# A batch's last norm shared by two engines, the exponentials in the other order, and three top-value steps one slot later

**Profile.** How to read it: one execution, slowest core, us unless ns; L and a number is a source line. 1 busy time by engine, 2 the same in 40 slices (tenths; PEclk the granted TensorE clock), 3 DMA queues, 4 the chain that set the end, 5 groups by cost and what they waited for, 6 DMA issues and landing times.

```text
span 518.1 us, 10381 instructions
## 1 busy us (share of the span) xinstructions
PE 507.3 (98%) x3372; PEld 457.0 (88%) x3372; DVE 354.8 (68%) x1025; ACT 308.4 (60%) x746; POOL 340.7 (66%) x396
## 2 busy tenths in 40 slices
PE   8999999999999999999999999999999999999995
PEld 6899899999999999999988988888788888888894
DVE  2678878889888887888896548564534444444466
ACT  5887778778777777786767554673223333322234
POOL 6866768778677887766769555988736464633324
PEclk9999999999999999999999999999999999999998
DMA  7742121133222211221210152342053333112012
GB/s 216 220 137 61 33 84 53 52 92 102 75 68 65 72 41 54 74 60 52 63 32 11 33 197 90 111 135 83 6 178 118 120 95 121 62 62 62 30 52 84
DMA packets 27382, 43.47 MB, mean 84 GB/s; under 512 B 4160, under 2 KB 11968, under 8 KB 27328
## 3 DMA queue, kind: packets, MB, share of 16 engines
q1 hardware_dynamic: 27328, 42.79, 27.4%
HBM read 41.60 MB, written 1.18 MB: 83 GB/s over the span
## 4 chain that ended last, share of the span: by engine, by line
PE 79%; POOL 8%; DVE 7%; issue 3%; ACT 2%; ACTq 0%; POOLq 0%; DVEq 0%
PE bank_f L1271 11%; PE bank_f L1273 11%; PE bank_f L1272 11%; PE bank_s L1271 5%; PE bank_a L1271 5%; PE bank_a L1273 5%; PE bank_a L1272 5%; PE bank_s L1273 4%; PE bank_s L1272 4%; PE bank_t L1405 3%; PE bank_z L1273 3%; PE bank_z L1272 3%; PE bank_z L1271 2%; PE bank_s L1392 2%; POOL wf_lo L580 2%
## 5 line engine op out<-in xcount | busy, mean ns | idle before, releaser
L730 POOL TENSOR_TENSOR silu_c<-silu_g,cw 128x512 f32<-128x512 f32 (+1 forms) x52 | 64.6, 1243 | 83.3 <-ACT silu_g L927 48.8
L974 DVE TENSOR_TENSOR h_lo<-h_sb,h_hi 128x512 fp32r<-128x512 f32 (+1 forms) x52 | 57.0, 1095 | 70.0 <-ACT h_hi L935 69.9
L596 POOL TENSOR_SCALAR probs_n<-probs,inv_sum,zero 128x128 f32<-128x128 f32 (+1 forms) x128 | 63.9, 509 | 54.0 <-DVE inv_sum L1013 52.5
L807 ACT ACTIVATE probs<-s_neg,row_min 128x128 f32<-128x128 f32 (+1 forms) x128 | 57.0, 447 | 43.9 <-DVE row_min L1007 43.9
L974 DVE TENSOR_TENSOR qk<-bank_f,qk 128x512 fp32r<-128x512 f32 x64 | 44.1, 690 | 12.4 <-ACT qk L776 12.4
L580 POOL TENSOR_TENSOR wf_lo<-wf_raw,wf_hi 128x768 fp32r<-128x768 f32 x24 | 47.9, 1995 | 1.3 <-DVE xs L1079 1.0
L776 ACT ACTIVATE qk<-bank_f 128x512 fp32r<-128x512 f32 x64 | 37.5, 586 | 18.8 <-PE bank_f L1273 18.6
L927 ACT ACTIVATE silu_g<-bank_s 128x512 f32<-128x512 f32 (+1 forms) x26 | 14.6, 563 | 52.3 <-PE bank_s L1273 52.3
L927 ACT ACTIVATE silu_g<-bank_f 128x512 f32<-128x512 f32 (+1 forms) x26 | 14.6, 563 | 47.9 <-PE bank_f L1273 47.9
L580 POOL TENSOR_TENSOR v_lo<-v_raw,v_hi 128x512 fp32r<-128x512 f32 x32 | 42.3, 1321 | 1.0 <-ACT v_hi L788 1.0
L935 ACT ACTIVATE h_hi<-h_sb 128x512 fp32r<-128x512 f32 (+1 forms) x52 | 30.8, 593 | 17.7 <-DVE h_sb L1224 17.7
(11 more groups left out here) (239 smaller groups left out, 1872.7 us busy)
## 6 DMA issues: line engine op xcount, KB each, us to landing
wf_raw<-w_ffn SPq DMA_DIRECT2D x24, 384.0 KB, 3.9
cw<-combine_dram SPq DMA_DIRECT2D x29, 192.0 KB, 2.9
raw_b<-w_qk SPq DMA_DIRECT2D x16, 256.0 KB, 2.8
raw_v<-w_v SPq DMA_DIRECT2D x16, 256.0 KB, 2.6
raw_o<-w_o SPq DMA_DIRECT2D x32, 128.0 KB, 2.2
raw_a<-w_qk SPq DMA_DIRECT2D x15, 256.0 KB, 2.6
cw<-combine_dram SPq DMA_DIRECT2D x30, 128.0 KB, 2.9
cw<-combine_dram SPq DMA_DIRECT2D x33, 64.0 KB, 2.6
```

What stands on the lines that cost most here:

```text
L596: pool.tensor_scalar(dst[:, part], probs[:, part], inv_sum[:, j:j + 1], zero[:, 0:1], ALU.mult, ALU.add).then_inc(norm_done, 1)
L730: pool.tensor_tensor(silu_c[n % 2][:, part], silu_g[n % 2][:, part], cw[n % CW_BUFS][:, part], ALU.mult).then_inc(silu_c_done, 1)
L807: act.activation(probs[:, part], s_neg[:, part], ACT.Exp, bias=row_min[:, j:j + 1], scale=-1.0, accum_out=row_sum[:, j:j + 1]).then_inc(ex ...
L974: return dve.tensor_tensor(dst, src, hi.bitcast(F32), ALU.subtract)
```

**Starting point.**

- median of 3 runs: 520.05 us (519.73 to 520.6)
- the profiled execution: 519.89 us
- its span: 518.1 us
- PE busy: 507.3 us, 98% of the span
- DVE busy: 354.8 us, 68%
- POOL busy: 340.7 us, 66%
- ACT busy: 308.4 us, 60%
- granted PE clock, mean: 0.997
- share of the chain that ended last: PE 79%, POOL 8%, DVE 7%, issue 3%, ACT 2%

**Reference program.**

```python
x = _layernorm(x + attn(x))                # 16 heads of 128, causal softmax
x = _layernorm(x + xattn(ctx_512, x))      # adjacency of the context
x = _layernorm(x + ffn(x))                 # 32 experts of width 96, 8 of them weighted

# xattn: similarity of context tokens, the top 76 of each row of 256 kept
sim = jnp.einsum('bhnd,bhmd->bnm', Q, K) / (sqrt(d) * H)
threshold = jax.lax.top_k(sim, 76)[0][:, :, -1:]
A = sigmoid(sim) * (sim >= threshold)
A = (A + jnp.swapaxes(A, -1, -2)) * 0.5
out = (1 - g) * adj_raw + g * A            # adj_raw is x, g = sigmoid(gamma_raw)
```

**Change tried.** It has three parts. The three top-value steps that DVE did in slot 56 are done in slot 57. ScalarE takes the exponentials of a slot's second tile as soon as that tile's minima are there, then those of the first tile; before, it waited for both and took the first tile first. In the last norm of batch 2, ScalarE does tile 4 and GpSimd tile 5 (behind its two tiles of batch 0); before, ScalarE did both. The stores' waits are counted accordingly.

```diff
-TOPK_OF_SLOT.update({35: 0, 36: 3, 42: 0, 43: 0, 45: 2, 46: 2})
+TOPK_OF_SLOT.update({56: 0, 57: 3, 35: 0, 36: 3, 42: 0, 43: 0, 45: 2, 46: 2})
...
             for b in (1, 0, 2):
-                sp.wait_ge(y_done[b], 1)
+                sp.wait_ge(y_done[b], 1 if b == 1 else 2)
...
             pool.wait_ge(h_lo_done, NBLOCKS)
-            for t in (0, 1):
-                ins = pool.tensor_scalar(xs[:, t, :], xs[:, t, :], mv[:, t, 0:1], rstd[:, t:t + 1], ALU.subtract, ALU.mult)
-            ins.then_inc(y_done[0], 1)
+            for t in (0, 1, 5):
+                if t == 5:
+                    pool.wait_ge(rstd_done[2], 2)
+                pool.tensor_scalar(xs[:, t, :], xs[:, t, :], mv[:, t, 0:1], rstd[:, t:t + 1], ALU.subtract, ALU.mult).then_inc(y_done[t // 2], 1)
...
             def exponent(n):
-                act.wait_ge(masked, 2 * n + 2)
                 wait(act, norm_done, 2 * n)
-                for j, part in enumerate((slice(0, P), slice(P, 3 * P))):
+                for j, part in ((1, slice(P, 3 * P)), (0, slice(0, P))):
+                    act.wait_ge(masked, 2 * n + (2, 1)[j])
                     act.activation(probs[:, part], s_neg[:, part], ACT.Exp, bias=row_min[:, j:j + 1], scale=-1.0,
                                    accum_out=row_sum[:, j:j + 1]).then_inc(exp_done, 1)
...
             def last_norm(b):
                 act.wait_ge(shift_done[2], b)
-                for t in (2 * b, 2 * b + 1):
+                for t in (2 * b, 2 * b + 1)[:2 if b in FIRST else 1]:
                     ins = act.activation(xs[:, t, :], xs[:, t, :], ACT.Identity, bias=shift[:, t:t + 1], scale=rstd[:, t:t + 1])
                 ins.then_inc(y_done[b], 1)
```

**Estimate beforehand.** The prediction took TensorE to bound the kernel through slots and blocks, and the last norms and their stores to set the end. It summed 520.05 - 0.64 = 519.4, said 519.5 us as some may come back, range 518.9 to 520.2.

**Outcome.** New time over old: 0.9977, so close to no change.

The kernel takes 519.13 us (median of 20 runs, 518.54 to 519.83); the kernel before, run beside it, 520.34 us (median of 20, 519.64 to 520.8). The ratio is 0.9977 with a 95% interval of 0.9971 to 0.9984, so the change is worth 1.2 us, between 0.8 and 1.5.

A forecast was written before the change was run, and what follows sets the result against it.

The forecast's parts named there:

- The two waits: Near slot 56, TensorE waits twice for normalised probabilities; each costs about 0.32 us, both 0.64, and both should go.
- The first wait's working: Slot 56's reciprocal runs at 270.44 behind two top-value steps, its sums there about 0.8 us earlier; GpSimd starts that much sooner.
- GpSimd's row of work: GpSimd, busy without a gap from slot 56's normalising to the second transposes, moves up by about 0.8 us.
- the second wait: TensorE's wait at the second transposes, about 0.32 us, should go as GpSimd's work moves up.
- the steps, at two waits and 0.64 us: Moving the top-value steps from slot 56 to 57 removes both TensorE waits for normalised probabilities, 0.64 us together.
- the next tight wait: Some of the 0.64 us may come back there, so 519.5 us was said instead of 519.4.
- the exponentials' order: Shortens each slot's latency by perhaps 0.2 us, but no other slot waits for it: no further gain.
- The tail: GpSimd's tile takes 1.22 us, ending near 514.8 as ScalarE's pair did (514.83): no gain, perhaps 0.1 us lost.
- The starting point: The time of the kernel before, 520.05 us, from which the forecast took off 0.64 us.
- The strongest way to the other side: Slot 57's steps delay the next projection's low part and a bank, GpSimd's tile ends late: 520.5 us; slower by over 0.2%: 0.06.

**Why the prediction was right, and what it mis-sized.**

**The main cause.** The change gained 1.2 us, and most of it comes from the three top-value steps that VectorE no longer does in slot 56. Two of them stood in front of that slot's reciprocal, so GpSimd began to normalise late and ran late for 15 us, and TensorE waited for it at three places. Moving only the steps made the kernel 0.94 us faster (519.37 against 520.31 us), and the profiles, compared by the starts of the same matmuls, show 1.04 us, of which 0.36, 0.39 and 0.26 lie at those places; for the whole change they show 1.21. Leaving the steps in slot 56 and only putting the reciprocal ahead of them gave 1.27 us (ratio 0.9978, 0.9968 to 0.9988), which the times do not tell from the whole change, and 0.83 us in the profiles. So most of it hung on the place of one 0.16 us instruction in VectorE's queue. The new order of the exponentials gives the rest, 0.17 us in the profiles of the whole change.

**The two waits.** Right in cause and size: the prediction put 0.32 us on each of two waits of TensorE for normalised probabilities, from the gap of 0.56 us ahead of the transposes where neighbours have 0.24. After the change both gaps are 0.23 us. With what follows them, since three transposes that don't wait are also 0.06 us shorter, each was worth 0.38 us.

**The first wait's working.** The prediction read that slot 56's sums were there about 0.8 us before the reciprocal. They were there 1.28 us before it (ScalarE's last read of them ends at 269.16, the reciprocal starts at 270.44); 0.86 us is what the steps took of that, and 0.86 us is by how much the reciprocal came earlier once TensorE's own shift of 0.18 us is taken off. The size was right, the reading was not. It also left out that GpSimd's normalising was itself longer:

```profile
270.70 1.21 POOL L596 TENSOR_SCALAR probs_n<-probs,inv_sum,zero 128x128 f32<-128x128 f32 x2 [2.18 <-DVE inv_sum L1013]
```

It takes 1.21 us in the three kernels where VectorE's third step, the one that writes `adj`, stands right behind the reciprocal, and 0.98 or 0.99 us in the three where it does not. After the change the normalising ends 0.82 us ahead of its transposes; before, 0.05 us. So an estimate from these numbers is that the late start alone (0.86 us against 0.77 to spare) would have left a first wait of only 0.1 us, and that the longer normalising made it 0.32.

**GpSimd's row of work.** Right: the prediction took the second wait to go with the first because GpSimd was busy without a gap between the two. With only the reciprocal moved ahead, slot 57's own reciprocal came no earlier, and the second wait went all the same.

**The first term that was mis-sized: the steps, at two waits and 0.64 us.** They were worth 1.04 us. The sum stopped at the two waits; 0.11 us of the rest is the shorter transposes behind them. The greater part is a third wait. The same row of GpSimd's work runs on for another ten microseconds, to the routing weights; VectorE sums these, and `z_lo` (the low part of the weighed values) stands behind that sum in VectorE's queue. TensorE needs `z_lo` for the output projection. There it had waited 0.18 us in the kernel before:

```profile
284.96 1.12 DVE L1149 TENSOR_REDUCE prim_all<-prim_each 128x128 f32<-128x512 f32 x1 [0.65 <-POOL prim_each L663]
...
285.99 0.68 DVE L974 TENSOR_TENSOR z_lo<-bank_z,z_hi 128x512 fp32r<-128x512 f32 x1
...
286.73 0.39 PE L1271 MATMUL bank_a<-wo_hi,z_hi 128*128 128x256 f32 x1 [0.18 <-DVE z_lo L974]
```

With the steps moved alone, 0.26 us came off at this matmul. The line for this wait stood in the same list of TensorE's waits as the two that were counted; it named VectorE, and the sum passed it over. The prediction expected the next tight wait to take some of the gain back; in this kernel the next one along the row gave more.

**The second: the exponentials' order, at nothing because "no other slot waits for it".** Two places did wait. In the profile of the exponentials alone TensorE wins 0.15 us at 19 us, where a bank is freed by work that follows the exponentials, and 0.14 us at slot 56's `z_lo`, 0.33 us in all; by the times it measured 0.26 us with an interval that includes zero (ratio 0.9985 to 1.0003). On top of the moved steps it adds 0.17 us: 0.14 at 19 us, and 0.03 from slot 55 on (1.07 against 1.04), as TensorE then waits at slot 60's `z_lo`, which follows GpSimd's row, and gives back there what slot 56 gave. From slot 55 on the terms of the whole change are 0.14 (slot 56's `z_lo`) + 0.38 + 0.38 + 0.12 (slot 60's `z_lo`) + 0.05 = 1.07 us, and with the 0.14 at 19 us they make 1.21, of which the prediction had 0.64. That VectorE waited 6 us less for the sums in the 64 slots is true, and all but 0.3 us of it was worth nothing.

**The tail.** Right: the prediction gave the shared norm nothing, as GpSimd's tile takes 1.22 us and ends when ScalarE's second tile had ended. Shared alone, the norm left the time at 520.2 against 520.31 us (ratio 0.9989 to 1.0007), and the last stores are issued 1.89 us after the reciprocal as before.

**The starting point.** The predicted 519.5 was counted down from 520.05 us, a median of three; over 20 runs the kernel before has 520.34. The prediction came within 0.4 us of the measured 519.13 us by starting 0.3 us low and taking off too little: the two errors offset each other, and that is luck. The forecast time was nearer than the forecast gain (0.55 against 1.2 us). The measured gain is 0.23%, with an interval of 0.16 to 0.29%, so it fell on the far side of the 0.2% within which the prediction put 0.81 of its chance.

**The strongest way to the other side**, slot 57's steps holding up the next projection's low part, did not come about: after the change that part is done by 273.57 (VectorE's subtraction starts at 272.89 and takes 0.68 us), and TensorE needs the bank at 274.83.

**What to carry to other kernels.**

When a wait ends with an engine whose work is back to back, follow that engine's row to where it next goes idle and count every wait along it, also those that the list puts down to another engine; one late start costs at each of them (here 0.36, 0.39 and 0.26 us). On an in-order queue put the short instruction that another engine needs ahead of the long ones that nobody waits for: that alone, without moving work to another slot, gave 0.83 of the 1.04 us here. Shorter waits on an engine off the critical path are no gain until the bottleneck engine shows one: 6 us of them gave 0.3 us, at two places where TensorE stood close behind.

**What was not expected of the hardware.**

The first 20 us moved TensorE's whole row by -0.2 to +0.7 us between profiled executions, though three of these five kernels differ from the kernel before in nothing up to slot 56. In one of them TensorE's first four 128x512 matmuls took 0.50 to 0.99 us, where the kernel before has 0.72 for the first and 0.39 for the next, at a recorded clock of 1.00 in both; in the kernel after, the context landed 1.2 us later. That is as large as the effects looked for, so two profiles of one execution each can't be compared by their spans. Matmul against matmul, the head can be taken off, but not unread: 0.14 us of the change's gain lay in it.

VectorE and GpSimd slow each other in places. In the tail VectorE's two norm tiles took 0.74 us without GpSimd beside them and 0.95 us with it; the first of the two stayed at 0.42 us and the second rose from 0.41 to 0.62. VectorE's step that writes `adj` took 0.48 us beside GpSimd's normalising in the kernel before, and the normalising was the one that ran longer (1.21 against 0.98 us), on the way to TensorE's first wait. Beside GpSimd's routing work in slot 57 the step took 0.76 us with the steps moved alone, and in the whole change 0.52 us while GpSimd's part rose from 0.46 to 0.64; there the costs stayed off TensorE's path. Which operands bring them about no run tells apart.
